# Three value pieces of the expert attention as split halves instead of whole fp32

## The diff under test

The value pieces of heads 3, 4 and 5 leave the list of whole pieces. Their high halves are cast by ScalarE and their low halves made by GpSimd, and TensorE takes 12 bf16 matmuls for each in place of the whole fp32 product. They now stand in the queue for the 4 pairs of buffers: before, the value pieces of heads 6, 7 and 8 and the first output piece took the pairs that the four qk pieces left; now those go to the value pieces of heads 3, 4, 5 and 6, and the pieces of head 7, head 8 and the first output piece follow when products 3, 4 and 5 are done. The low half of head 8 moves from GpSimd to VectorE. The raw buffers of heads 3, 4 and 5 come free when the pieces are lowered.

```diff
-WHOLE = [("qkv", i) for i in range(3)] + [("out", 0)] + [("wv", h) for h in range(AHEAD)] + [("w2", 0), ("w2", 1)]
+WHOLE = [("qkv", i) for i in range(3)] + [("out", 0)] + [("wv", h) for h in range(3)] + [("w2", 0), ("w2", 1)]
...
-        self.by = [... or (kind, n) == ("w1", 3) else "pool"
+        self.by = [... or (kind, n) in (("wv", 8), ("w1", 3)) else "pool"
...
-        split_steps = [f"qk{n}" for n in range(4)] + [f"v{h}" for h in range(AHEAD, H)] + [f"y{h}" for h in range(H)]
+        split_steps = [f"qk{n}" for n in range(4)] + [f"v{h}" for h in range(H) if ("wv", h) not in WHOLE] + [f"y{h}" for h in range(H)]
...
             def values(h):
                 if h >= 2:
                     pe.wait_ge(*by_dve.after(f"weigh{h - 2}"))
-                if h < AHEAD:
+                if ("wv", h) in WHOLE:
                     product(nc, psV[h % 2][:], chunks(xT), chunks(stream.whole(pe, "wv", h))).then_inc(*by_pe.step(f"v{h}"))
                 else:
                     w = stream.piece(pe, "wv", h)
```

More of the change, by code:

```diff
@@ L154, in __init__ @@
         self.issued, self.high_n, self.low_n = 0, 0, {"dve": 0, "pool": 0}
-        self.by = ["" if (kind, n) in WHOLE else "pool" if kind == "qk" else "dve" if kind == "w2" or (i % 2 == 0 and i > self.order.index(("wo", 0))) or (kind, n) == ("w1", 3) else "pool"
+        self.by = ["" if (kind, n) in WHOLE else "pool" if kind == "qk" else "dve" if kind == "w2" or (i % 2 == 0 and i > self.order.index(("wo", 0))) or (kind, n) in (("wv", 8), ("w1", 3)) else "pool"
                    for i, (kind, n) in enumerate(self.order)]
```

## The computation

```python
def _gate(x, Wsel):                       # 16 heads, 8 experts, the best 2 kept
    s = jax.nn.sigmoid(jnp.einsum('bsd,hed->bhse', x, Wsel))
    _, idx = jax.lax.top_k(s, K)
    return s * jax.nn.one_hot(idx, E, dtype=s.dtype).sum(-2)

def _moe_attn(x, Wq, Wk, Wv, Wo, Wsel_v, Wsel_o):
    q = _rope(jnp.einsum('bsd,hdp->bhsp', x, Wq))
    k = _rope(jnp.einsum('bsd,hdp->bhsp', x, Wk))
    gv = _gate(x, Wsel_v)
    v = jnp.einsum('bsd,bhse,hedp->bhsp', x, gv, Wv)
    att = jax.nn.softmax(jnp.einsum('bhsp,bhtp->bhst', q, k) / np.sqrt(P), axis=-1)
    o = jnp.einsum('bhst,bhtp->bhsp', att, v)
    go = _gate(x, Wsel_o)
    return jnp.einsum('bhsp,bhse,hepd->bsd', o, go, Wo)

# around it: x = x + src, src = LN(x + moe), src = LN(src + relu(src W1 + b1) W2 + b2)
```

## The kernel as it stood

| what | value |
|---|---|
| times, us | 373.16, 371.28, 374.25 (median 373.16) |
| the profiled execution's own time, us | 376.06 |
| its span on the slowest core, us | 374.3 (cores 365.3 to 374.3) |
| TensorE matmul busy | 333.8 us, 89% of the span |
| VectorE busy | 265.0 us, 71% |
| ScalarE busy | 200.5 us, 54% |
| GpSimd busy | 129.4 us, 35% |
| 128 x 2048 cast to the high half on ScalarE, mean | 1902 ns |
| low half on GpSimd, mean | 4892 ns |
| low half on VectorE, mean | 2704 ns |
| DMA | 68.89 MB, mean 184 GB/s |

### Profiler output for the unedited kernel

How to read it: one execution, slowest core, us unless ns; L and a number is a source line. 1 busy time by engine, 2 the same in 40 slices (tenths; PEclk the granted TensorE clock), 3 DMA queues, 4 the chain that set the end, 5 groups by cost and what they waited for, 6 DMA issues and landing times.

```text
span 374.3 us, 7380 instructions; the slowest of 8 cores (365.3 to 374.3 us)
## 1 busy us (share of the span) xinstructions
PE 333.8 (89%) x2958; PEld 226.8 (61%) x2958; DVE 265.0 (71%) x446; ACT 200.5 (54%) x309; POOL 129.4 (35%) x79
## 2 busy tenths in 40 slices
PE   5679799999869999877789989999999997997993
PEld 5228746985659577755486744654555554554982
DVE  0676479979837999889513369556988999676753
ACT  2555047657626766569134424560778777574600
POOL 6034200005000002200017710880379999855001
PEclk9689899999969999969899999989999999999998
DMA  6999203419661034094099999977999999920000
GB/s 149 320 335 203 64 2 79 94 46 193 81 159 30 3 80 93 2 293 158 0 279 326 333 336 348 365 263 237 313 340 345 332 353 337 338 101 2 3 2 28
DMA packets 16644, 68.89 MB, mean 184 GB/s; under 512 B 3916, under 2 KB 4300, under 8 KB 10210
## 3 DMA queue, kind: packets, MB, share of 16 engines
q1 hardware_dynamic: 15698, 67.94, 59.1%
q0 software_dynamic: 912, 0.48, 0.6%
HBM read 61.37 MB, written 0.26 MB: 165 GB/s over the span
## 4 chain that ended last, share of the span: by engine, by line
PE 38%; DVE 7%; POOL 2%; issue 2%; ACT 1%; DVEq 0%
PE ma_psV L224 6%; PE sa_bank L224 4%; DVE halves L196 3%; PE ma_psY L53 2%; PE ma_quad L244 2%; PE ma_psY L55 2%; PE ma_psY L54 2%; PE ff_bank L224 2%; PE ma_psV L55 2%; PE ma_psV L54 2%; PE ma_psV L53 2%; PE ff_bank L53 1%; PE ff_bank L54 1%; PE ff_bank L55 1%; POOL halves L196 1%
## 5 line engine op out<-in xcount | busy, mean ns | idle before, releaser
L196 POOL TENSOR_TENSOR halves<-raw,halves 128x2048 bf16<-128x2048 f32 x13 | 63.4, 4892 | 32.8 <-ACT halves L184 32.8
L184 ACT CAST halves<-raw 128x2048 bf16<-128x2048 f32 x25 | 47.4, 1902 | 17.5 <-PE ma_psV L55 9.5
L737 ACT ACTIVATE xa_probs<-xa_psT 128x512 f32<-128x512 f32 x64 | 38.1, 599 | 33.9 <-PE xa_psT L636 33.2
L785 DVE TENSOR_REDUCE xa_row_max<-xa_psS 128x1 f32<-128x512 f32 x64 | 42.9, 685 | 11.5 <-PE xa_psS L624 10.8
L53 PE MATMUL xa_psP<-halves,context 128*128 128x128 bf16 x256 | 47.5, 227 | 0.0
L54 PE MATMUL xa_psP<-halves,context 128*128 128x128 bf16 x256 | 47.4, 227 | 0.0
L55 PE MATMUL xa_psP<-halves,context 128*128 128x128 bf16 x256 | 47.3, 227 | 0.0
L799 DVE TENSOR_TENSOR xa_pT<-xa_probs,xa_pT 128x512 bf16<-128x512 f32 x60 | 42.4, 709 | 0.2
L196 POOL TENSOR_TENSOR halves<-context,halves 128x2048 bf16<-128x2048 f32 x7 | 34.1, 4885 | 22.1 <-DVE ma_pT L1246 18.0
L739 ACT ACTIVATE xa_pT<-xa_psT 128x512 bf16<-128x512 f32 x60 | 35.7, 594 | 0.0
L624 PE MATMUL xa_psS<-xa_k_lanes,xa_q_lanes 97*128 97x512 bf16 x64 | 24.3, 389 | 11.6 <-DMA xa_k_lanes<-xa_k_hi 4.9
(11 more groups left out here) (238 smaller groups left out, 780.3 us busy)
## 6 DMA issues: line engine op xcount, KB each, us to landing
raw<-in_stream SPq DMA_DIRECT2D x32, 1024.0 KB, 14.2
context<-in_stream SPq DMA_DIRECT2D x16, 1024.0 KB, 14.0
xa_k_lanes<-xa_k_hi SPq DMA_DIRECT2D x64, 64.0 KB, 2.4
xa_k_lanes<-in_ctx SPq DMA_DIRECT2D x4, 512.0 KB, 10.0
xa_v_parts<-in_ctx SPq DMA_DIRECT2D x4, 512.0 KB, 13.2
xa_k_lanes<-xa_k_lo SPq DMA_DIRECT2D x32, 64.0 KB, 2.4
xa_wqo<-in_xattn_wq SPq DMA_DIRECT2D x1, 1024.0 KB, 15.4
xa_wqo<-in_xattn_wo SPq DMA_DIRECT2D x1, 1024.0 KB, 5.0
```

The source lines that it names most:

```text
L184: (self.nc.scalar.copy(hi, raw) if by == "act" else self.nc.gpsimd.tensor_scalar(hi, raw, 1.0, None, ALU.mult)).then_inc(self.high_done, 1)
L196: engine.tensor_tensor(lo, self.raw[i % self.slots], hi, ALU.subtract).then_inc(self.low_done[by], 1)
L737: ins = nc.scalar.activation(probs[:, k, :], src, ACT.Exp, scale=DH ** -0.5)
L785: nc.vector.tensor_reduce(row_max[:, a % 2, k:k + 1], src, AX.X, ALU.max).then_inc(s.sem_drained["S", "dve"], 1)
```

## Measured

The kernel now needs 1.9% more time.

The changed kernel took 381.23 us (median) against 372.6 us: 1.0191 of the time before, 95% interval 1.0141 to 1.0242. Run a second time beside the kernel before it took 379.31 us, 1.0204 (1.0127 to 1.0282). The forecast of 371.5 us, with a range of 369.0 to 373.8, missed, and on the wrong side. In some runs two cores show a lower granted clock and the run is longer, as in one of the four of the changed kernel (392.06 us, 0.886 and 0.889 on the two cores); the medians include such runs, the ratios leave them out.

The account below looks back on a forecast made before the run. The prediction took TensorE to bound the stretch of the change: of 3.0 us saved there, 0.7 to 1.5 survive VectorE's added low half, and later steps may let some more through. Forecast 371.5 us, 1.7 less, range 369.0 to 373.8.

Parts of the forecast that it names:

- The saving on TensorE: Value products of heads 3 to 5: whole about 3.9, 3.4 and 3.4 us, split 2.59 us each, saving about 3.0 us.
- the halves come in time: GpSimd's low halves for heads 3 to 6 ready at 239.4 to 251.5 us, head 7's at 258, each before its product.
- VectorE's term: Before the first output product, head 8's added 2.3 us low half leaves 0.7 to 1.5 of 3.0 us saved.
- slow VectorE somewhat: GpSimd's late first output piece overlaps VectorE's work before the first output product and slows it; no size given.
- the strongest way to the other side: Low halves of heads 7, 8 and first output piece collide on VectorE and GpSimd, stretched towards 3.7 and 6 us: 375.5 us.
- The chance of 0.06 for this side: Whole kernel slower by over 1%: chance 0.06, against 0.76 for within 1% and 0.18 for faster by over 1%.

Follow-up runs that it names:

- second profile of the kernel before: The kernel before, run again with no edit and timed against itself: 1.0021 (0.9986 to 1.0056) of its time, expert stage 118.8 us on every core.

## Afterwards

### Why the prediction was wrong

**The main cause.** The change makes the expert stage, counted from ScalarE's copy of the transposed tokens to VectorE's residual sum, 6.7 us longer (118.8 to 125.5 us, on six of eight cores of the first profile of the changed kernel and on all eight of the second), because GpSimd's low halves now fall on the same microseconds as VectorE's. Before, GpSimd had made its low halves up to the first output piece's by 249.3 us and then stood idle until 264.05 us, so VectorE's first low half, at 260.38 us, took 2.29 us (times of each kernel's own trace). With the buffers handed out later, GpSimd works at 251.65 to 255.73, 256.83 to 260.91 and 263.21 to 267.27 us, and VectorE stands still beside it: its two low halves, of the value pieces of heads 8 and 9, took 5.35 and 4.53 us. When GpSimd's low halves of the first two output pieces, the two beside them, were cut to 64 columns, with all else as in the changed kernel, VectorE's took 2.28 us each and the kernel 1.0004 of the time before, instead of 1.0191.

**The sum, as it turned out,** by the distances between the starts of VectorE's gating of the first heads (gate 1 is the first head's), changed against before: 1.6 us saved up to gate 1 (40.5 to 39.0 or 38.9); 1.3 lost to VectorE's added low half (2.8 to 4.1 from gate 1 to gate 2, measured with that low half alone); 3.1 and 2.2 lost to the two stops (4.12 to 7.18, and 4.71 to 6.96); 1.7 lost because the first output product ran in part at TensorE's lower clock (3.1 to 4.8). Together 6.7 us, which is what was measured.

**The saving on TensorE was oversized.** The prediction counted 3.0 us for three split products. 0.45 us of it was the first whole product at a lowered clock: in the second profile of the kernel before the three whole products take 3.44 us each by their starts, so the saving is 3 x (3.44 - 2.59), about 2.5 us. TensorE did reach the first head's attention 2.5 us earlier, but only 1.6 us reached gate 1; on the way, the scaling of the gates stood still behind GpSimd and took 2.06 instead of 0.29 us.

**That the halves come in time was right for heads 3 to 7.** Head 7's low half ended at 255.73 us, and its product began at 257.53. The prediction had it ready at 258 us, but its own terms, product 3 near 250, a cast of 1.9 and a low half of 4.05 us, add up to 256. Head 8's low half, on VectorE, was late: it ended at 263.06 us, and TensorE stood idle from 260.88 to 263.72.

**The step that failed is VectorE's term.** The prediction let the added low half cost VectorE its usual 2.29 us, set that against the 3.0 us saved on TensorE, and kept 0.7 to 1.5 us of the saving; the overlap with GpSimd was to "slow VectorE somewhat" and got no number. (Its terms 268.4 - 3.0 + 2.3 put the operand of the first output product at 267.7 us, not at the 267 that it states.) In the changed kernel that operand was finished 5.0 us later than before, 53.2 us after the start of the stage instead of 48.1 (second profile of the kernel before), as the overlap stopped VectorE for 3.1 and 2.2 us. The prediction had the times in hand: it placed head 7's low half on GpSimd up to 258 us, the output piece's after that, and VectorE's two low halves in the same stretch. Two such low halves exclude each other.

It named this collision as the strongest way to the other side, at 375.5 us, 2.3 us over the time before. The way was the right one, and its size about a third: the stage alone grew by 6.7 us. GpSimd's low halves, which it saw stretched towards 6 us, kept their 4.1 us; the cost was 5.3 us of standing still on VectorE and 1.7 us of lowered clock after TensorE's waits, and the 1.6 us saved were all but used up by the 1.3 us of the added low half. The chance of 0.06 for this side was far too low, since the first trace of the kernel before showed the price. In its later steps VectorE's low halves grow from 2.28 to 3.66 us as GpSimd's move onto them:

```profile
277.84 2.59 DVE L196 TENSOR_TENSOR halves<-raw,halves 128x2048 bf16<-128x2048 f32 x1
...
301.14 3.66 DVE L196 TENSOR_TENSOR halves<-raw,halves 128x2048 bf16<-128x2048 f32 x1
```

```profile
273.31 4.97 POOL L196 TENSOR_TENSOR halves<-raw,halves 128x2048 bf16<-128x2048 f32 x1 [1.35 <-ACT halves L184]
...
290.67 11.98 POOL L196 TENSOR_TENSOR halves<-context,halves 128x2048 bf16<-128x2048 f32 x2 [0.20 <-ACT halves L184]
```

VectorE's end at 280.43 and 304.80 us, both 2.15 us after GpSimd's end at 278.28 and 302.65: the same stop as in the changed kernel.

The Trainium skill states this in "SBUF — State Buffer", section "Who interferes with whom": a VectorE instruction with two SBUF inputs contends with a GpSimd instruction that reads SBUF, the pair of ports that they share is an exclusive lock, and the order of issue decides who blocks. The traces agree: 5.35 us with GpSimd first, 2.35 us where VectorE came ahead of GpSimd's next low half (GpSimd's two then took 10.17 instead of 8.1 us), and 0.69 us for the weighing, which reads one input from PSUM, in the middle of a GpSimd low half.

**Which part of the change does it.** The late buffers alone, in the kernel before, make one collision: head 9's low half 4.75 us, stage 121.3 to 122.9 us, the kernel 1.0159. VectorE's added low half alone makes none: 2.28 us, stage 120.1 us. With that low half back on GpSimd the changed kernel took 1.0026; VectorE then came just ahead of GpSimd's next low half, and TensorE waited 2.16 us for GpSimd instead. The 6.7 us need both: the late buffers bring GpSimd's work into this stretch, and head 8's low half makes VectorE arrive after GpSimd, twice.

**TensorE's clock.** After the waits of 2.84 and 2.79 us a part of the matmuls went from 0.38 to 0.63 us, and the granted clock of the stretch from 260 to 270 us was 0.83: partly at 1.2 instead of 2.4 GHz. The Trainium skill gives the same two levels in "TensorE: Matmul & The Clock Gate", section "What's actually happening". On two cores of the first profile the first output product ran at 0.38 us per matmul all through, and their stage was 123.8 instead of 125.5 us, which prices the clock at 1.7 us. In the kernel before, where TensorE had no wait ahead of this product, gates 3 and 4 are 3.1 us apart on all cores of both profiles; so the lower clock is read here as a consequence of the waits and not as a cause of its own, though no run set out to test that.

**What stays open.** With the late buffers alone the stage explains 2.5 to 4.1 of about 5.9 us (the interval of the ratio begins at 3.7). The rest lies ahead of the expert stage, in the first 42 us, where the kernels have the same instructions and wait for their first loads; there the mean of the cores was 39.6 and 41.0 us in two profiles of the kernel before, and 40.1 to 42.5 in the others. Whether that is chance or depends on the kernel was not settled. It does not touch the main cause: the same 6.7 us stand in the expert stage in both profiles of the changed kernel.

### What to carry to other kernels

Where two engines share a way to memory, cost an operation that moves in time by what the other engine does in that microsecond, not by its length elsewhere in the trace: here the second engine's idle hole of 15 us was what made VectorE's 2.3 us cheap. Ask of every later buffer which engine will now work later, and beside whom. An operation with two inputs in SBUF whose length differs between two places in one trace (2.28 and 3.66 us here) is the sign to look for.

### What the runs showed of the hardware that was not expected

VectorE's wait for GpSimd is no wait in the profile: it is part of the instruction's length, to the tenth (the three held low halves of heads 8 and 9 end 2.15 to 2.16 us after GpSimd's, and two later ones of the kernel before 2.15 us after). It hits small operations too: the scaling of the gates, 128 x 128, went from 0.29 to 2.06 us, and a GpSimd low half of 64 columns from 0.31 to 1.07 us behind VectorE.
